# Interactions held in two halves, the last chunk turned into two banks, and 192-byte scratch writes in a recommendation kernel

## The diff under test

Five edits. The scratch memset writes 192 bytes per partition instead of 256. POOL stops twice per tile, after field 7 until the first bank of interactions is done and after field 10 until the second is done; PE computes the first bank, then turn 0 of the next tile, then the second bank, and ACT's moves of the first bank stand ahead of its keep of group 0. In the last tile layer4 of the early samples stands ahead of turn 2 instead of behind it. The last chunk is transposed twice, into `turned[1]` and into `inter[0]`; DVE copies the even field from the one, ACT the odd field from the other, behind its keep of group 2. Field products 2 of the last tile are cut: two chunks between the banks of interactions, two behind the second bank.

```diff
-PACE = 256
+PACE = 192
+HOLDS = [7, 10]
...
                         paced = nc.gpsimd.memset(pace[:, t * NF + s, :], 0)
-                    if t and g == 0:
-                        paced.then_inc(gathers_held, 1)
-                        pool.wait_ge(inter_done, 2 * t)
+                        if t and s in HOLDS:
+                            paced.then_inc(gathers_held, 1)
+                            pool.wait_ge(inter_done, 2 * (t - 1) + HOLDS.index(s) + 1)
...
+                if t == LAST and g == NG - 1:
+                    moved(t - 1)
+                    mm = nc.tensor.transpose(inter[0][:, 0:P],
+                                             gathered[:, t, 2 * c0:2 * c0 + 2, :].rearrange("p f d -> p (f d)"), ident)
                 mm.then_inc(group_turned, 1)
...
                 pe.wait_ge(kept_dve if g % 2 else kept_act, t * 2 + g // 2 + 1)
+                if t == LAST and g == NG - 1:
+                    pe.wait_ge(kept_act, t * 2 + 3)
...
                 if t < LAST:
-                    pe.wait_ge(gathers_held, t + 1)
+                    pe.wait_ge(gathers_held, 2 * t + k + 1)
...
                 if t:
-                    interactions(t - 1)
+                    interactions(t - 1, 0)
                 turn(t, 0)
+                if t:
+                    interactions(t - 1, 1)
                 field_products(t, 0)
                 if t:
                     pair_product(t - 1)
                     z1_to_features(t - 1, at_once)
                 turn(t, 1)
...
-            interactions(LAST, (0,))
-            field_products(LAST, 2)
-            interactions(LAST, (1,))
+            layer2(early, LAST - 1, [[(m, k) for m in range(2) for k in range(K1)]], (acc[0], acc[1]))
+            field_products(LAST, 1)
+            layer3(early, 0, acc[2])
+            layer4(early, 0, acc[0])
+            turn(LAST, 2)
+            turn(LAST, 3)
+            c0, c1 = GROUPS[2]
+            interactions(LAST, 0)
+            field_products(LAST, 2, (c0, c0 + 2))
+            interactions(LAST, 1)
+            field_products(LAST, 2, (c0 + 2, c1))
             field_products(LAST, 3)
             pair_product(LAST)
...
+                if t:
+                    moves(t - 1, 0)
                 keep(t, 0)
                 if t:
-                    moves(t - 1)
+                    moves(t - 1, 1)
                     z1_relu(t - 1, at_once)
...
-            moves(LAST)
+            act.wait_ge(group_turned, TILES * NG)
+            nc.scalar.activation(odds(LAST, NG - 1), inter[0][D:P, 0:P].rearrange("p (c b) -> p c b", b=P), ACT.Copy) \
+              .then_inc(kept_act, 1)
+            moves(LAST, 0)
+            moves(LAST, 1)
...
-                keep(t, 3)
-            moves(LAST)
+                if t < LAST:
+                    keep(t, 3)
+            dve.wait_ge(group_turned, TILES * NG)
+            nc.vector.tensor_copy(evens(LAST, NG - 1), turned_all(NG - 1)).then_inc(kept_dve, 1)
```

More of the change, by code:

```diff
@@ L244, in kept, with field_products @@
                 pe.wait_ge(kept_dve if g % 2 else kept_act, t * 2 + g // 2 + 1)
[L246 removed]
+                if t == LAST and g == NG - 1:
+                    pe.wait_ge(kept_act, t * 2 + 3)
+            def field_products(t, g, chunks=None):
                 if t == 0:
@@ L249, in field_products, with interactions @@
                 kept(t, g)
-                for c in range(*GROUPS[g]):
+                for c in range(*(chunks or GROUPS[g])):
                     nc.tensor.matmul(acc[t][:], emb[:, tile_of(t), place(2 * c)], w[:, c, :],
                                      start=(c == 0), stop=False)
[L254 to L261, removed]
-                if t < LAST:
-                    pe.wait_ge(gathers_held, t + 1)
[L264 to L269, removed]
+            def interactions(t, k):
+                if k == 0:
+                    if t == 0:
+                        pe.wait_ge(dense_placed, 1)
+                    kept(t, 2)
+                    kept(t, 3)
+                    if t:
+                        moved(t - 1)
+                if t < LAST:
+                    pe.wait_ge(gathers_held, 2 * t + k + 1)
+                for b in range(BANK_FROM[k], BANK_FROM[k + 1]):
+                    j, n = b % 4, (b - BANK_FROM[k]) // 4
+                    mm = nc.tensor.matmul(inter[k][QUAD * j:QUAD * j + PLACES, n * PLACES:(n + 1) * PLACES],
+                                          emb[0:D, t * P + b, :], emb[0:D, t * P + b, :], start=True, stop=True)
+                mm.then_inc(inter_done, 1)
             def moved(t):
@@ L331, in _ @@
                 turn(t, 1)
[L332 to L339, removed]
                 if t < LAST:
+                    field_products(t, 1)
+                    turn(t, 2)
                     field_products(t, 2)
-                turn(t, 3)
-                if t < LAST:
+                    turn(t, 3)
                     field_products(t, 3)
-            interactions(LAST, (0,))
-            field_products(LAST, 2)
-            interactions(LAST, (1,))
+            layer2(early, LAST - 1, [[(m, k) for m in range(2) for k in range(K1)]], (acc[0], acc[1]))
[9 more added lines that the diff above has]
+            field_products(LAST, 2, (c0 + 2, c1))
             field_products(LAST, 3)
@@ L372, in keep, with moves @@
                 nc.scalar.activation(odds(t, g), turned_odds(g), ACT.Copy).then_inc(kept_act, 1)
[L374 to L379, removed]
+            def moves(t, k):
+                act.wait_ge(inter_done, t * 2 + k + 1)
+                last = move(lambda dst, src: nc.scalar.activation(dst, src, ACT.Copy), t, k, (0, 1))
+                if k == 1:
+                    last.then_inc(moved_act, 1)
             def z1_relu(t, steps):
@@ L445, in keep, with moves @@
                 nc.vector.tensor_copy(odds(t, g), turned_odds(g)).then_inc(kept_dve, 1)
[L447 to L452, removed]
+            def moves(t, k):
+                dve.wait_ge(inter_done, t * 2 + k + 1)
+                last = move(nc.vector.tensor_copy, t, k, (2, 3))
+                if k == 1:
+                    last.then_inc(moved_dve, 1)
             def z1_features(t, steps):
```

## What the kernel has to compute

```python
h = relu(dense @ dw1 + db1)
dense_emb = relu(h @ dw2 + db2)                    # 512 x 64
sparse_emb = emb_tables[f_ids, sparse_idx]         # 512 x 26 x 64, a gather
emb = concatenate([dense_emb[:, None, :], sparse_emb], axis=1)
inter = einsum('bfd,bgd->bfg', emb, emb)           # 27 x 27 per sample
pairs = inter[:, iu0, iu1]                         # upper triangle, 351 numbers
z = concatenate([emb.reshape(512, -1), pairs], axis=1)
z = relu(z @ ow1 + ob1)                            # 512 wide
z = relu(z @ ow2 + ob2)                            # 256
z = relu(z @ ow3 + ob3)                            # 128
return z @ ow4 + ob4
```

## Baseline

| | us |
|---|---|
| median of three runs | 199.66 (199.54 to 201.08) |
| profiled execution, its own time | 201.8 |
| span of that execution in the trace | 200.0 |
| POOL busy | 133.7 |
| PE busy | 132.8 |
| ACT busy | 48.3 |
| DVE busy | 43.2 |

### Its profile

How to read it: one execution, slowest core, us unless ns; L and a number is a source line. 1 busy time by engine, 2 the same in 40 slices (tenths; PEclk the granted TensorE clock), 3 DMA queues, 4 the chain that set the end, 5 groups by cost and what they waited for, 6 DMA issues and landing times.

```text
span 200.0 us, 3081 instructions
## 1 busy us (share of the span) xinstructions
PE 132.8 (66%) x1300; PEld 68.6 (34%) x1300; DVE 43.2 (22%) x98; ACT 48.3 (24%) x95; POOL 133.7 (67%) x213
## 2 busy tenths in 40 slices
PE   1500395349646985466539967787459899796995
PEld 0000243133433433233523433334324356353443
DVE  2700004000362005001460022001640051255011
ACT  0340400040019410130059010210095110555011
POOL 3888989898429889898169898987098989000000
PEclk9999999855955899969655995769958999969699
DMA  5999332221202322222113322213023223000000
GB/s 177 384 364 334 70 24 23 24 22 21 23 3 23 23 26 23 21 25 22 14 11 28 23 23 21 27 20 23 9 20 22 22 26 25 7 3 3 0 0 0
DMA packets 4576, 9.80 MB, mean 49 GB/s; under 512 B 2065, under 2 KB 2065, under 8 KB 3922
## 3 DMA queue, kind: packets, MB, share of 16 engines
q0 software_dynamic: 3328, 3.41, 19.9%
q1 hardware_dynamic: 1010, 5.30, 6.6%
q10 hardware_dynamic: 224, 0.89, 1.4%
HBM read 9.59 MB, written 0.00 MB: 48 GB/s over the span
## 4 chain that ended last, share of the span: by engine, by line
POOL 55%; PE 26%; issue 12%; ACT 3%; DVE 2%; DMA 1%
POOL gathered L210 41%; POOL pace L214 14%; PE acc L251 7%; PE acc L283 7%; PE inter L267 6%; PE acc L301 4%; DVE pairs L182 1%; ACT emb L372 1%; ACT emb L371 1%; DMA idx_raw<-idx 1%; ACT z3t L393 0%; ACT z L384 0%; DVE z1t L457 0%; PE acc L292 0%; PE acc L311 0%
## 5 line engine op out<-in xcount | busy, mean ns | idle before, releaser
L210 POOL DMA_INDIRECT gathered<-tables,rows x104 | 99.3, 955 | 36.0 <-PE inter L267 17.1
L251 PE MATMUL acc<-w,emb 128*128 128x512 f32 x104 | 69.6, 823 | 26.3 <-ACT emb L372 16.3
L251 PEld LDWEIGHTS acc<-w,emb 128*128 128x128 f32 x104 | 31.6, 318 | 57.4 <-issue 32.6
L214 POOL MEMSET pace<- 128x256 uint8 x104 | 34.2, 329 | 0.1
L371 ACT ACTIVATE emb<-turned 128x512 f32<-128x512 f32 x8 | 8.8, 1102 | 93.0 <-PE turned L238 73.7
L283 PE MATMUL acc<-w,pairs 128*128 128x512 f32 x56 | 26.6, 630 | 2.0 <-DVE pairs L182 2.0
L182 DVE COPY pairs<-inter 28x96 f32<-28x96 f32 (+1 forms) x64 | 22.1, 345 | 20.0 <-PE inter L267 19.2
L378 ACT ACTIVATE pairs<-inter 28x96 f32<-28x96 f32 (+1 forms) x64 | 22.2, 347 | 5.8 <-PE inter L267 5.0
L238 PE MATMUL turned<-small,gathered 128*128 128x128 f32 x52 | 10.5, 325 | 15.9 <-DMA gathered<-tables,rows 15.9
L444 DVE COPY emb<-turned 128x512 f32<-128x512 f32 (+1 forms) x8 | 5.9, 732 | 67.6 <-PE turned L238 67.6
L267 PE MATMUL inter<-emb 64*28 64x28 f32 x1024 | 11.1, 199 | 11.3 <-issue 7.3
(11 more groups left out here) (43 smaller groups left out, 25.1 us busy)
## 6 DMA issues: line engine op xcount, KB each, us to landing
w<-w SPq DMA_DIRECT2D x5, 1024.0 KB, 12.1
gathered<-tables,rows POOLq DMA_INDIRECT x104, 3.3
small<-small_pack ACTq DMA_DIRECT2D x1, 706.5 KB, 7.1
dense_sb<-dense_pack ACTq DMA_DIRECT2D x1, 160.5 KB, 3.3
idx_raw<-idx SPq DMA_DIRECT2D x1, 39.0 KB
idx_raw<-idx SPq DMA_DIRECT2D x1, 13.0 KB, 1.7
out<-y SPq DMA_DIRECT2D x1, 2.0 KB
```

What stands on the lines that cost most here:

```text
L210: pool.indirect_dma_start(out=gathered[:, t, s, :], out_offset=None, in_=tables, in_offset=bass.IndirectOffsetOnAxis(ap=rows[:, t, s:s + 1 ...
L214: paced = nc.gpsimd.memset(pace[:, t * NF + s, :], 0)
L251: nc.tensor.matmul(acc[t][:], emb[:, tile_of(t), place(2 * c)], w[:, c, :], start=(c == 0), stop=False)
```

## Timing with the edit

The edit saved 3.9% of the run time.

| | before | after |
|---|---|---|
| median, us | 200.37 (199.54 to 202.74, four runs) | 192.25 (191.47 to 192.89, four runs) |
| ratio to before, with its 95% interval | | 0.9606 [0.9534, 0.9679] |
| profiled execution, us | 201.8 | 192.67 |
| its span, us | 200.0 | 190.9 |

The kernel became faster by 4%, inside the range, 3.85 us above the predicted 188.4. The forecast was made against profiled executions, 190.5 us; like with like it missed by 2.2 us. The other 1.7 us are the distance of a profiled execution from its median, 2.1 us before (from 199.66, the median of three runs that the forecast used; 200.37 is that of four) and 0.4 now.

What follows compares the result with a forecast made beforehand. POOL's gather steps set the time up to the third hold, then PE, which is nearly as late. Interactions 7.6 us sooner plus 3.7 us in the tail take 11.3 us off the span: 188.4 us median, range 185 to 193.5.

Steps and rivals of the forecast that it cites:

- the stall was a fetch: PE's stalls inside the interactions, 2.70, 2.11 and 2.50 us, read as PE waiting for its next block of instructions.
- Rival 1: Stalls belong to many small matmuls, not a fetch, and return in the second banks: 7.3 us, 195.7 us; chance 7%.
- the memset: POOL's scratch memset after each gather: 64 bytes fewer save 57 ns, so a step takes 1.388 us.
- rival 2: The shorter scratch memset saves nothing, the rest as forecast: 191.8 us; chance 8%.
- PE's lateness at the third hold: At POOL's third stop PE, not POOL, comes last, late by 1 us: POOL there at 130.35, PE at 131.3.
- the first bank: First half of the interactions at each hold: 128 passes of 9.6 ns, 1.23 us.
- the upper end: Slow bound, 193.5 us: a memset that saves nothing and a first bank at the low clock at each hold (3 x 0.6).
- the last tile's interactions: PE's interactions in the last tile start at 166.7 instead of 174.31, 7.6 us sooner.
- the tail: Last tile, from first bank to end of pair product: 15.1 us instead of 18.8, 3.7 us less.
- Rival 3: PE's clock stays low after idle time between the banks, passes cost 0.8 instead of 0.44: slower, 202.4 us; chance 5%.
- layer4 ahead of turn 2: Last tile: layer4 with its wait for ACT now precedes turn 2 and adds 1.25 us.
- ACT's third copy: Last tile: ACT, the later engine, gets a third copy from the turn into two banks, priced at 0.39 us.

Runs made afterwards that it cites:

- e2: Changed kernel with one hold per tile (both banks together after field 7), 192-byte memset and new last tile kept: 197.57 us, 0.9787 of before, span 195.0.
- h1: e4 with POOL's stops after fields 7 and 8, one gather between the banks: 191.11 us, 0.9572 of before, span 189.7.
- e4: Changed kernel with layer4 behind turn 2 again and the last chunk turned once; the cut of field products 2 stays: 191.19 us, 0.9481 of before, span 189.2.
- e3: Changed kernel with the last tile's old code, field products 2 whole between the banks: 194.99 us, 0.9651 of before, span 193.1.
- e1: Changed kernel with the scratch memset back at 256 bytes: 194.91 us, span 191.6.
- f1: e4 with the scratch memset at 128 bytes: 192.02 us, 0.9482 of before, span 189.5.
- f3: e4 with a memset of 512 bytes in place of 192 behind the gather at the first stop: 189.94 us, 0.9395 of before, span 188.9.
- g3: e4 with the second stop after field 9 instead of 10: 189.12 us, 0.9361 of before, span 188.0.
- f2: e4 without holds, POOL and PE never waiting for each other at the interactions: 284.04 us, 1.4037 of before, span 282.0.
- h2: g3 with the scratch memset at 256 bytes: 192.02 us, 0.9607 of before, span 190.1.
- g1: e4 without holds and with the scratch memset at 320 bytes: 246.84 us in one run, span 245.0.

## Looking back

### Why the prediction was right or wrong

**Right: the stall was a fetch, and the split hides it.** e2 puts the split at 4.1 us of span; it finds the stalls at the same passes, and h1 finds them shortened at the same places. All eight end 1.3 to 1.6 us behind the landing of a block of q8. Of the two blocks in the earlier trace rows only the one that lands at 55.71 lies in the stall; the other moves at 58.22, behind it. The stalls end 4.1 to 5.0 us after the start of the interactions; the second bank starts 5.8 to 7.1 us after it in the changed kernel, and the blocks have landed by then (53.97, 95.80 and 135.91). Rival 1, a stall that belongs to many small matmuls, falls. The Trainium skill ("Runtime: NRT & Kernel Launch", Instruction fetch mechanics) has an engine fetch the next block while it executes the current one, and calls the cost of crossing a block "mostly hidden". The changed kernel's first hold agrees with the former: its block moves from 53.01 on, while PE is still in the first bank. "Hidden" holds here only where the program gives the fetch that long.

**Right: the memset.** 275 ns against 272; rival 2 falls. PE's lateness at the third hold came as forecast: POOL's memset ended there at 132.57, PE started at 133.35, 33.0 us after field products 0 (forecast 32.9).

**Wrong: the first bank.** The step that failed is the first bank, priced at 128 passes of 9.6 ns, 1.23 us, with no stop. It took 2.72 us at the first hold and 2.34 at the second: at the second, 40 passes in 0.69 us (0.31 over the forecast), the stop of 0.39, and 88 passes at 14.4 ns, 0.43 over; at the first the same three are 0.63, 0.44 and 0.43. Part of this is the clock: at these two holds it was granted at 0.50 over both pieces, and at the third, without a stop, at 1.00. At 14.4 ns a pass a bank takes 1.84 us, which I had kept for the upper end; so 0.61 us of either miss are the clock, and 0.88 and 0.50 us are the stop and the slower passes ahead of it, for which I had nothing. The duration came from a stream with a step of 1.445 us, and I changed that step in the same sum. From there the miss can be followed: field products 0 came at 59.65, 100.35 and 140.69 (forecast 58.6, 98.35 and 138.9), the last tile's interactions at 168.44 (166.7), 1.74 us late, and the tail took 15.6 us instead of 15.1. 1.74 + 0.46 are the 2.2 us.

**The clock is not the cause of that stop.** In e4 the granted clock was 1.00 over the first 41 passes, ahead of 0.77 us of stop, and 0.50 over the passes behind it; the second bank at 58.02 ran at 0.50 and did not stop. Rival 3 did not come: the span's mean granted clock is 0.874, before 0.845. Nor does every pause of that length cost the clock: before, the passes behind 2.70 us at the first hold ran at 0.50, those behind 2.50 us at the third, from 143.40 to 144.20, at 1.00.

**Right: the tail.** Forecast 3.7 us for the cut; e4 against e3 shows 3.9 of span, 3.7 of them from the last tile's first bank to the end of its pair product (18.9 to 15.2).

**Right: the two other edits of the last tile are losses.** I had taken 1.25 us of loss for layer4 ahead of turn 2 and 0.39 for ACT's third copy, 1.64 together; e4 shows 1.7. One by one they were not tried.

**What the parts are worth,** each undone alone in the spans: memset 0.7 (e1), split 4.1 (e2), last tile 2.2 (e3), 7.0 of the 9.1 us. The parts do not add: if the last tile's 2.2 us do, memset and split together are worth 6.9, and the memset some 2.8 beside one hold (6.9 - 4.1, an estimate) against 0.7 beside two.

**What stays open.** What the gathers take away from PE's interactions, and whether ACT's late copy in f1 has the same cause. The runs show that it follows the gathers' spacing, with the same bytes per gather, and that it is not the fetch of a block: in e4 the first stop ends at 52.04, and the next block moves at 52.81. Which part of the chip it is was not settled.

### What to carry to other kernels

Price an operation from a trace in which its neighbours run at the rate they will have, above all when the same change alters that rate. A stall that no wait explains should be placed by its position in the instruction stream: one that returns at the same instruction, just behind the landing of a block of instructions, is a fetch, and other work between the two sides of it hides it (here where the second side started 4.0 us or more after the first; at 3.0 and 3.2 us it stalled again); one that returns at the same distance behind another engine's work belongs to that work. A filler that slows a stream of gathers may be what lets another engine run: shorten it step by step and look at the other engines, not at the stream.

### What the runs showed of the hardware that was not expected

Indirect gathers of 128 rows of 256 bytes, one behind the other, hold up PE's interactions by their spacing (and once, perhaps, ACT's copy):

| step of a gather and its memset, us | runs | what was seen |
|---|---|---|
| 1.335, held | f1 | ACT's copy 5.6 us late, field products late; at the second hold stops of 0.96 and 0.53 us |
| 1.39, held | after, e2, e3, e4, f3, g3, h1 | PE stops 0.2 to 0.9 us behind 38 to 42 passes (in g3 and h1 once in two pieces), unless it starts 0.9 us or more behind the end of the last gather |
| 1.39, not held | f2 | 61 passes in 80 us, all in the interactions |
| 1.44, held | before, e1, h2 | no such stop in nine first banks |
| 1.50, not held | g1 | 385 passes in 80 us, four to six at a time in the interactions |

Neither the DMA share (0.26 to 0.28) nor the time from issue to landing (3.3 us before, 3.4 after) gives it away.
